# A graph network kernel: how far gathers run ahead, and how many banks take the sums

## The diff under test

In `aggregate` there are seven PSUM banks instead of four, of which TensorE may be six ahead; GpSimd waits four times a window, for the matmul 14 steps back. In the pair stage the gathers may be five tiles ahead instead of eight. In the context stage the gathers of tile 3 and on wait for the stage's own progress. In the last stage the gathers of blocks 1 and 2 wait for the tiles that are added up.

```diff
@@ aggregate
-    R = 4
+    BANKS = 7
+    R = BANKS - 1
+    LEAD = K + 1
-        part = [... for b in range(R)]
+        part = [... for b in range(BANKS)]
-                for first, last in ((0, 7), (7, K)):
-                    pool.wait_ge(summed, n * K + (last + D))
+                for first, last in zip(PARTS, PARTS[1:]):
+                    pool.wait_ge(summed, n * K + (last + 2 * D - LEAD))
-                                            part[(h * K + b) % R][:, 0:2, :], ALU.add)
+                                            part[b % BANKS][:, 0:2, :], ALU.add)
-                        mm = nc.tensor.matmul(part[(h * K + b) % R][:, half, :],
+                        mm = nc.tensor.matmul(part[b % BANKS][:, half, :],
@@ pairs_and_channels
-    R, S = 8, 4
+    R, S, LEAD = 8, 4, 5
-                if t >= R:
-                    pool.wait_ge(xp_ready, t - R + 1)
+                if t >= LEAD:
+                    pool.wait_ge(xp_ready, t - LEAD + 1)
@@ GraphMix.early_pool, called from context_stage
         for t in range(self.Z):
+            if t > 2:
+                pool.wait_ge(summed, S4 + 2 * (t - 2))
             self.fetch(t)
@@ gates_and_combine
                 for t in range(a, z):
+                    if n:
+                        before, here = CUTS[n - 1], a - CUTS[n - 1]
+                        pool.wait_ge(combine.done, max(1, before + (t - a) * here // (z - a)))
```

More of the change, by code:

```diff
@@ L684, in aggregate @@
         pick = [sb(f"pick{b}", [P, P]) for b in range(K)]
-        part = [c.enter_context(nc.psum_tensor(f"{tag}_part{b}", [P, 4, P], F32)) for b in range(R)]
+        part = [c.enter_context(nc.psum_tensor(f"{tag}_part{b}", [P, 4, P], F32)) for b in range(BANKS)]
         idx_ready, pick_ready = sem("idx_ready"), sem("pick_ready")
@@ L754, in window @@
                     nc.vector.tensor_tensor(acc[:, :, ds(at[b], P)], acc[:, :, ds(at[b], P)],
-                                            part[(h * K + b) % R][:, 0:2, :], ALU.add).then_inc(added, 1)
+                                            part[b % BANKS][:, 0:2, :], ALU.add).then_inc(added, 1)
                     make_pick(s + AHEAD, (b + AHEAD) % K)
@@ L2777, in _ @@
         def _(pool):
-            gm.early_pool(pool)
+            gm.early_pool(pool, summed)
         @block.vector
@@ L3040, in early_vector, with early_pool @@
         dve.drain().then_inc(self.set_up, 1)
-    def early_pool(self, pool):
+    def early_pool(self, pool, summed):
         pool.wait_ge(self.degrees, 1)
         for t in range(self.Z):
+            if t > 2:
+                pool.wait_ge(summed, S4 + 2 * (t - 2))
             self.fetch(t)
```

## The program it belongs to

```python
def _hconv(x, src, dst, ew, w1, b1, w2, b2, g, b):            # layer 0, twice: the aggregations
    h = relu(x @ w1 + b1)
    agg = segment_sum(ew[:, None] * h[src], dst, num_segments=N)
    return relu(_bn(agg @ w2 + b2, g, b))

y = y + y_e * w_full[..., e, None]                            # two of 8 experts a row: the pair stage
k = softmax(k, axis=2); context = einsum('bhld,bhle->bhde', k, v)        # the context stage
x + z_in[in_deg] + z_out[out_deg] + cent_term + vor_term + sum3d         # rows z are gathered

agg = segment_sum(h[src] * alpha, dst) + b_gat                # last stage: gates of 4 experts from
scores = layernorm(agg).mean(heads)                           # sums that lie in memory by segment,
out = out + g[..., None] * (gelu(x @ W1[e] + b1[e]) @ W2[e] + b2[e])     # then the experts' rows added
```

## Where the time went without the edit

| what | before |
|---|---|
| time, median of three | 7,329.62 us |
| profiled execution, time and span | 7,336.45 us, 7,334.7 us |
| busy: TensorE, weight loads, VectorE, ScalarE, GpSimd | 4,098.7, 3,416.6, 3,010.7, 924.2, 4,264.4 us |
| granted clock of TensorE, mean | 0.706 |
| first aggregation, first to last add | about 651 to 2,001 us |
| second aggregation, first to last add | about 2,312 to 3,673 us |
| pair stage, gathers | 4,949.5 to 5,109.7 us |
| last stage, gathers | 7,131.9 to 7,192.7 us |
| DMA, mean over the span | 94 GB/s |

### One profiled run, no edit

The page is one execution under the profiler, slowest core; times in us unless marked ns, Lnnn a source line. Parts: engine busy times, 40 slices in busy tenths (PEclk is TensorE's granted clock), DMA queues, the critical chain, the costliest instruction groups (busy, mean ns, idle before and its releaser), DMA issues. The chain is left out here.

```text
span 7334.7 us, 72362 instructions
## 1 busy us (share of the span) xinstructions
PE 4098.7 (56%) x19230; PEld 3416.6 (47%) x19230; DVE 3010.7 (41%) x8089; ACT 924.2 (13%) x2361; POOL 4264.4 (58%) x3891
## 2 busy tenths in 40 slices
PE   4675555554566555455544407988695455555560
PEld 3554544544534454444534406876463343443450
DVE  5554444444433444444447776624360101101116
ACT  0121000000031000000032202323331101101110
POOL 1565555555566555555557866765246666666621
PEclk9666666666676666766666658999777677777785
DMA  4466222222254222222247755757232121111125
GB/s 147 88 127 179 81 78 83 79 79 82 73 91 111 82 82 78 82 79 82 75 81 142 144 182 117 167 103 225 74 111 66 26 45 39 37 33 39 26 86 176
DMA packets 694469, 692.22 MB, mean 94 GB/s; under 512 B 98365, under 2 KB 612105, under 8 KB 693438
## 3 DMA queue, kind: packets, MB, share of 16 engines
q0 software_dynamic: 244480, 323.25, 21.8%
q1 hardware_dynamic: 427778, 322.45, 14.6%
q10 hardware_dynamic: 21948, 43.73, 1.6%
HBM read 483.85 MB, written 205.22 MB: 94 GB/s over the span
## 5 line engine op out<-in xcount | busy, mean ns | idle before, releaser
L728 POOL DMA_INDIRECT a_msg<-h_d,a_idx x1664 | 1598.3, 961 | 1131.1 <-PE a_part L776 542.2
L776 PE MATMUL a_part<-a_pick,a_msg 128*128 128x128 f32 x6656 | 1304.1, 368 | 1299.7 <-DVE acc L754 780.2
L776 PEld LDWEIGHTS a_part<-a_pick,a_msg 128*128 128x128 f32 x6656 | 1188.9, 273 | 1407.6 <-issue 1395.1
L432 POOL DMA_INDIRECT sums_d<-ss_total,ss_row_i x784 | 1269.5, 1619 | 754.1 <-issue 450.5
L754 DVE TENSOR_TENSOR acc<-acc,a_part 128x256 f32 x1664 | 700.4, 421 | 1519.9 <-remote 1181.9
L3348 POOL DMA_INDIRECT es_edge<-gat_rows_d,el_idx x1024 | 987.9, 965 | 476.5 <-issue 287.1
L2410 PE MATMUL e_yp<-e_w,e_hid 128*128 128x256 f32 (+1 forms) x1568 | 468.9, 450 | 490.0 <-issue 282.0
L2352 DVE TENSOR_TENSOR e_y<-e_yp,e_b 128x512 f32<-128x512 f32 (+1 forms) x100 | 68.1, 681 | 1382.3 <-DMA pc_bo<-in_L_mix_b_out 1094.6
L2410 PEld LDWEIGHTS e_yp<-e_w,e_hid 128*128 128x128 f32 (+1 forms) x1568 | 353.8, 229 | 604.5 <-issue 326.4
L741 DVE TENSOR_SCALAR a_pick<-ramp,conv_rel,conv_weight 128x128 f32<-128x128 f32 x1680 | 591.7, 353 | 2.8 <-issue 1.6
L2398 PE MATMUL e_hp<-e_xT,e_w 128*128 128x256 f32 (+1 forms) x1600 | 433.2, 412 | 192.1 <-issue 172.7
(11 more groups left out here) (540 smaller groups left out, 5748.1 us busy)
## 6 DMA issues: line engine op xcount, KB each, us to landing
ss_key_row<-e_rows SPq DMA_DIRECT2D x98, 512.0 KB
ss_pay<-in_edge_attr SPq DMA_DIRECT2D x97, 512.0 KB
a_msg<-h_d,a_idx POOLq DMA_INDIRECT x1664
experts_d<-e_y SPq DMA_DIRECT2D x96, 256.0 KB
cb_y<-experts_d SPq DMA_DIRECT2D x48, 512.0 KB, 4.0
es_edge<-gat_rows_d,el_idx POOLq DMA_INDIRECT x1024
y_rows_d<-node_h ACTq DMA_DIRECT2D x28, 512.0 KB
e_xs<-y_rows_d SPq DMA_DIRECT2D x56, 256.0 KB
```

What stands on the lines that cost most here:

```text
L432: nc.gpsimd.indirect_dma_start(self.out_d[q], bass.IndirectOffsetOnAxis(ap=self.row_i[n % 4][:, j:j + 1], axis=0), self.total[n % 4][:, j, ...
L728: nc.gpsimd.indirect_dma_start(msg[(h % 2) * K + b][:], None, table, bass.IndirectOffsetOnAxis(ap=idx[h][:, b:b + 1], axis=0)).then_inc(ga ...
L776: mm = nc.tensor.matmul(part[(h * K + b) % R][:, half, :], msg[(h % 2) * K + b][:, half * P:(half + 1) * P], pick[b][:], start=True, stop= ...
```

## Forecast, written ahead of the run

The prediction took VectorE's stalls, slowed by gathers in progress, to hold up GpSimd in the aggregations. From 7,330 us it took 15 for the banks and 5 for the last stage: 7,310 us, range 7,190 to 7,355 us.

## Measured

Change in run time: -4.2%.

| what | before | after |
|---|---|---|
| time, median (range) | 7,338.8 us (7,327.5 to 7,368.3, 8 runs) | 7,035.0 us (7,015.7 to 7,047.0, 8 runs) |
| ratio, 95% interval | | 0.958 (0.956 to 0.960) |
| span of the profiled execution | 7,334.7 us | 7,032.7 us |
| first aggregation, first to last add | 1,350.1 us | 1,234.5 us |
| second aggregation, first to last add | 1,360.2 us | 1,236.1 us |

The kernel is 4.2% faster. Of the 302 us between the two spans the aggregations hold 239.7 (from the first to the last add), the context stage 39.0, the stretch behind the experts 13.3 and the pair stage 7.1.

The account below looks back on a forecast made before the run.

Parts of the forecast that it names:

- the gathers wait, and that VectorE stands behind it: Two aggregations: gathers need about 2,090 of 2,700 us at their own pace; GpSimd waits another 542 us for matmuls, behind them VectorE.
- about 11 us in every window: Aggregations: in a window of 13 steps VectorE adds in a burst, then stalls about 11 us, 10.95 before the first add.
- resumes after three more steps as before: Aggregations: with a lead of 14, GpSimd blocks inside VectorE's stall and resumes three steps later, in groups of three or four.
- most of the 2,700 us stay: Two aggregations, about 2,700 of 7,330 us: most of this time was expected to remain after the change.
- seven banks take some 15 us: Aggregations: seven banks remove part of the 139 us that adds wait for TensorE, an estimated 15 us.
- holding GpSimd to 14 gathers ahead instead of 26 blocks it at the same place and gives nothing: Aggregations: the shorter lead blocks GpSimd at an earlier step but the same place of the cycle, inside VectorE's stall.
- gathers slow VectorE's supply of instructions or registers: Aggregations: gathers in progress slow what VectorE is supplied with, and GpSimd's 26 buffers fill while it stalls.
- The 2.93 us that were left once gathers had ended: Aggregations: VectorE's stall of 10.95 us before the first add is 2.93 us once the last gather is out.
- the pair and context stages gain nothing: Pair and context stages: no gain expected, since their gathers have slack.
- the last stage gains about 5 us: Last stage: first work-out's tail runs free of gathers, each block's last two are exposed some 3 us; about 5 us gained.
- low end, 7,190 us: Aggregations: GpSimd pauses where VectorE stalls and shortens that stall by 1 us a window, giving about 7,190 us.
- The way to a slower time: Aggregations: 14 messages don't cover stall plus landing, TensorE waits half a microsecond in each of 128 windows: about 7,390 us.

## Looking back

### Why the prediction was wrong

**The main cause.** GpSimd stands still less. An aggregation takes 832 steps in windows of 13, and GpSimd issues one gather a step, every 1.25 us when nothing holds it: 1,040 us. What comes on top is mainly its pauses, idle times of over 1.3 us in which it waits for TensorE's products of earlier steps: 620 us in the two aggregations before, 391 us after. These 229 us are most of the 240 us that the traces give for the aggregations; another 22 us were gained at their ends, where after the last gather less work is left to do (45.1 us in both before, 22.8 after). With the changes to the aggregations alone the kernel took 7,077 us against 7,339 us, 262 of the 304 us gained.

A pause has two parts. Up to VectorE's next add it lasts 1.92 us before and 1.62 after, and these parts sum to nearly the same (234 and 231 us). From there to the next gather it took 3.17 us before and takes 1.12 us after; these parts fell from 386 to 160 us. Before, in 98 of 122 pauses all four banks held products that VectorE hadn't added yet, so TensorE couldn't go on, while GpSimd was let go only at the seventh product of a window: in the first aggregation 55 of 60 pauses before the first gather of a window end with the count of products at exactly seven. So VectorE had to resume and add several steps first (5.0 adds in a pause on average, 1.9 after), while GpSimd stood still. With seven banks as the only edit, which let two more products be done ahead, the kernel took 7,137 us. With four waits a window as the only edit, which ask for three or four steps at a time, it took 7,153 us. With these four waits and GpSimd held to 14 gathers ahead instead of 26 it took 7,128 us. Each of these alone took most of the gain, and all together gave 262 us.

**That the gathers wait, and that VectorE stands behind it: half right.** A stall of VectorE does come before the pause. But GpSimd sets the pace, and the pause goes on after VectorE has resumed; that second part was there in the rows (a pause of 6.67 us of which 2.4 us lay before the add) and was not priced. The stall was also read as about 11 us in every window. Before the first add of a window VectorE was idle for over 9 us in 50 of 126 windows and for less than 3.3 us in 48; the 11.9 us that it was idle before the adds of a window in the median are often split over several adds.

**That GpSimd, once blocked, "resumes after three more steps as before", so that most of the 2,700 us stay: the step that failed.** The three steps were seen and taken as unchanged. They are what the change removes: the part of the pauses behind VectorE's first add fell from 3.17 to 1.12 us each, 226 us in the two aggregations, where the prediction had nothing.

**That seven banks take some 15 us: wrong by more than ten times.** The banks were priced by the 139 us that adds waited for products, the wrong wait. They act on the other end, on how soon GpSimd is let go. Alone they gave 202 us.

**That holding GpSimd to 14 gathers ahead instead of 26 blocks it at the same place and gives nothing: about right for the pauses.** With the four waits already in, the shorter lead gave 25 us, with intervals that overlap, and left the sum of the pauses as it was (410 and 408 us). Some 20 of the 25 us lie behind the last gather of the two aggregations (44.1 to 24.6 us), a term that the prediction left out. But with two waits a window the lead matters through the counts that it sets: 25, 23, 21 and 19 took 7,189, 7,145, 7,156 and 7,263 us against 7,339 us with 26. Why 23 is fast was not foreseen, and a rule that gives all five times was not found; this stays open. VectorE doesn't always stall at the start of a window, as the reckoning of the counts assumed: with 19 most pauses met it late in one.

**That gathers slow VectorE's supply of instructions or registers: the slowing is there, its place was not.** At the start of a window VectorE loads 13 registers, and this load takes the same in the median before and after. The lines of its instructions, before and then after (min/median/max in ns):

```profile
L748 DVEq TENSOR_LOAD <-conv_tile_row x128: 17/2946/7925, 645.7 to 3659.4; - x128
```

```profile
L750 DVEq TENSOR_LOAD <-conv_tile_row x128: 4/2944/12264, 644.6 to 3410.4; - x128
```

The 2.93 us that were left once gathers had ended agree with this load. The rest of a stall of 10.95 us is some 8 us. That stall, before the change: VectorE's add before it started at 1,123.47 and the one after it at 1,135.10, and this is TensorE's timeline of that time:

```profile
1124.01 1.97 PE L776 MATMUL a_part<-a_pick,a_msg 128*128 128x128 f32 x16
1135.66 7.78 PE L776 MATMUL a_part<-a_pick,a_msg 128*128 128x128 f32 x48 [9.69 <-DVE acc L754]
```

TensorE had issued its four products by 1,126 and waited for an add; VectorE waited for a product. For some 8 us after the register load neither did anything, though the product that the add needs was among those issued.

The trace also holds the times of the semaphore updates by which engines report. None of the products' updates arrived between 1,122.2 and 1,134.9; then the four came within 0.18 us, though the products had been issued 0.45 us apart, and VectorE went on 0.03 us after the first. Meanwhile an update of VectorE (1,123.9) and those of landed gathers (up to 1,134.2) did arrive. So VectorE wasn't slow to act: TensorE's report came late. It came when the gathers stopped: of 49 idle times of over 9 us before an add in this trace (the first 30 adds of each aggregation left out), 48 ended while GpSimd paused, at most 2.7 us after its last gather. That GpSimd's own pause ends the stall fits this, but no run shows which way it works.

The last stage shows a wait of that kind inside one engine: the drain between two groups of adds of the same size, before the change, during and shortly after the gathers and then in the later stretch:

```profile
L2462 DVEq DRAIN  x13: 1185/2606/3977, 7166.6 to 7198.8; - x13
```

```profile
L2462 DVEq DRAIN  x83: 485/856/858, 7221.9 to 7329.7; - x83
```

So during long runs of gathers completions are seen late. With the aggregations alone changed the slowest drain was still 3.98 us; with the gathers of the last stage spread it was 0.92 us. As the Trainium skill says (Perfetto Trace Analysis, "Summary: the profiler window per engine type"), the end of a matmul is estimated by the profiler and the travel of a semaphore's update is hidden. The idle time of both engines in this trace agrees with that: it appears as a wait with no visible cause. The updates show that the report was late, not whether the product was; no experiment here separated the two.

**That the pair and context stages gain nothing: wrong for the context stage.** It gained 39 us (116.9 to 77.9), and the pair stage 7 us. The edit of the stage itself did that: with the aggregations alone changed the stage still took 115.7 us. There the rate of gathers was judged by the slack of its own data and not by what it does to others. Before: VectorE's subtraction of a tile (49 in the stage), and then the gathers, in the same stretches (stretch, its length, busy and count, granted clock, DMA share, GB/s):

```profile
5147.00:5164.00 17.00, 1.17 (x4) 0.71 0.73 239
5164.00:5190.00 26.00, 0.29 (x1) 0.56 0.36 106
5190.00:5210.00 20.00, 2.33 (x8) 0.63 0.02 7
5210.00:5222.00 12.00, 2.04 (x7) 1.00 0.00 0
```

```profile
5147.00:5164.00 17.00, 12.73 (x15) 0.71 0.73 239
5164.00:5190.00 26.00, 19.89 (x21) 0.56 0.36 106
5190.00:5210.00 20.00, 0.00 (x0) 0.63 0.02 7
```

And after, the same two:

```profile
4894.00:4906.00 12.00, 1.81 (x7) 0.77 0.74 231
4906.00:4918.00 12.00, 2.27 (x8) 1.00 0.31 94
```

```profile
4894.00:4906.00 12.00, 4.94 (x6) 0.77 0.74 231
4906.00:4918.00 12.00, 7.16 (x8) 1.00 0.31 94
```

Before, one tile passed in the last 26 us of the gathers, which were issued back to back for 48 us in all, eight in the 20 us behind them and then seven in 12 us. TensorE's lower granted clock (0.56 for 1.00) doesn't explain the 26 us: TensorE stood idle for 21.4 of them in one piece. After, 8 gathers lie in 12 us, and eight tiles pass in the same time. So it isn't a gather that costs, but a long run of them without a gap.

**That the last stage gains about 5 us: right in kind, too small.** The stretch behind the experts fell by 13 us. The slow drains are gone (the longest is 0.92 us for 3.98), and what is given back is the wait of VectorE for its rows, 11.0 us in one wait before and 28.5 us in three now. That is 17.5 us more, where some 3 us for each of two blocks had been reckoned:

```profile
  DMA es_edge<-seg_d,nt_last_i: 11.0, 1
```

```profile
  DMA es_edge<-seg_d,nt_last_i: 28.5, 3
```

**The range.** Its low end, 7,190 us, was the case of GpSimd's pauses cutting the stall by 1 us a window. The pauses did shorten, by 2.4 us each on average (5.08 to 2.73), and nothing in the range allowed for that. The way to a slower time, that 14 messages are too few to cover a stall so that TensorE waits, had been priced at half a microsecond in each of 128 windows, 64 us. That wait came and was longer: in the trace after, products wait 155.2 us for messages in all, where the trace before shows none. It did not make the kernel slower, since GpSimd and not TensorE sets the pace of the aggregations.

### What to carry to other kernels

Take a producer (here GpSimd with its gathers) that is busy nearly all the time and is let go by a count of its consumer's work (here TensorE's products). Ask how far that count can get while the engine behind the consumer (here VectorE with its adds) is stalled. If the count that the producer needs lies beyond, the producer stands still after the stall as well, and more banks or finer waits shorten that. Price a wait by the engine that sets the pace, here GpSimd's pauses, and not by the idle time of the engine that the edit names. A shorter lead also leaves less work behind the last gather. And spread gathers whose data is wanted much later: with a long run of them the context stage took 116.9 us, with the same gathers spread 77.9 us.

### What the runs showed of the hardware

Long runs of indirect gathers, one every 1.25 us, made completions on other engines late, with few bytes moved. In the last stage VectorE's drain took 2.61 us (median) instead of 0.86 us, where all DMA together moved 10 GB/s (from 7,160 to 7,178 us; the mean of the span is 94). In the context stage one tile passed in the last 26 us of the gathers, against seven in 12 us later. In the aggregation the updates of four products came together, some 9 us after the last of them had been issued (1,125.7 and 1,134.9 to 1,135.1). The effect starts late: in the last stage the first 22 us of gathers left VectorE's short instructions at their normal distance (0.26 us), in the context stage some 10 us passed; and it fades some 6 us after the last gather. What carries it (signals, acknowledged writes or something else) is not shown. The load of 13 registers from SBUF took 2.95 us in the median before and 2.94 after; most of the 128 loads lie within 0.15 us of that (90 before, 73 after), and many of the others took some 1.1 us.
